# Four stack buffers in three attention phases, another order and placement of work in the first phase's 66-step loop, and four banks for its last sums

## The chip, the cores and the metric

The kernel runs on one core of a Trainium2 chip. The metric is device time in microseconds (us), the median of repeated runs. One profiled execution gives the rows shown here. TensorE (PE) does matmuls and transposes, VectorE (DVE) and ScalarE (ACT) elementwise work, GpSimd (POOL) a little of it and the gathers by index, SyncE (SP) issues most other DMAs.

## The reference: four layers of attention and feed-forward on x (8, 256, 256)

Eight phases follow each other, each with a barrier at its end: per layer an attention block and a feed-forward block, every one `x = x + block(layernorm(x))`. Two kinds matter here.

The first attention block (called m here, after its tiles) is an mLSTM form over 8 batches, 8 heads of 32:

```
pos_emb = rpe[hops]                                  # 256 x 256 table rows of 256
k_hop = einsum('bhvc,vmhc->bhvm', qh, pe)
C = (qk + k_hop) * D                                 # D = exp(log_D - max), causal
Cn = C / (normalizer + EPS);  h = Cn @ vh
hn = (h - mean) / sqrt(var + LN_EPS) * w + b         # per head
```

The attention blocks of layers 1, 2 and 3 are softmax attention with 16 heads of 16 over 256 keys; in layer 1 all heads share one key and value, gathered by an argmax:

```
att = softmax(einsum('bhqd,bhkd->bhqk', qh, kh) * scale)
y = einsum('bhqk,bhkd->bhqd', att, vh);  out = y @ Wc
```

## The kernel before, in words

**First phase (`phase_mlstm`).** `k_hop` needs, for each causal pair (v, m), one row of the table `rpe`. `hop_slots` cuts the pairs into 66 slots of at most four indirect DMAs (gathers) of 128 rows: tile (0,0) of queries and keys in slots 0 to 16, tile (1,0) in slots 17 to 48, tile (1,1) in slots 49 to 65. A diagonal tile packs two query rows into each gather and four such units into a slot; tile (1,0) has two units of two gathers in a slot. There are 258 gathers, issued by POOL into a ring of four slot buffers (`m_rows`).

One loop over `STEPS` steps is written out on each engine. At step i PE transposes slot i (`turn_rows`, L1845; ACT copies it, L2022), multiplies slot i-1 with the queries (`multiply`, L1866; ACT copies it, L2028) and transposes slot i-2 back (`turn_back`, L1879; DVE takes it into the hop tiles at `take`, L2128). POOL's gather for slot i waits until slot i-4 was turned. Other work hangs at steps given by tables of numbers:

- `QK_AT`: the q·k products of (part, pair of batches). A part is one of the three tiles.
- `PREP_AT`: per (part, batch) DVE makes a decay table (`prepare`, L2170 and for two of the parts L2173) from one that SP loads (L1717) into one of three buffers; ACT takes its exp (L1952). `MULT_AT`: DVE multiplies it in (`weigh`, L2184). `PV_AT`: PE forms the sums with the values (L1818).
- `POST_AT`: three pieces of the per-head normalisation of query tile 0 (`finish`), for two batches at a time.
- `UNIT_AT`: 24 "units" that prepare later phases: 16 of keys (8 batches for layers 2 and 3), 8 of values. For a key unit PE makes a projection (L1836), ACT takes its first bf16 part (`first_part`, L1991), DVE the rest (`rest_of`, L2194), ACT the second part (L1996), DVE the third (`third_part`, L2199), and ACT issues the store to DRAM (`store_keys`, L2001) two steps after the unit. There are two buffers, so unit u's `first_part` waits for the store of unit u-2. A value unit is a matmul (L1833), one copy (L2006) and a store (L2011) one step later.

After the loop come the sums of the last part for 8 batches: DVE weighs all eight, PE multiplies them into two banks in turn, DVE adds each sum to `U` (L2292), and after each four batches `finish` normalises and adds to x.

**Attention phases (`phase_attention`, layers 1 to 3).** They work batch by batch; one round of 16 heads is called a block here. In block b, head step s, PE makes the logits of (b, s), a product for the row maxima of block b+1 or b+2 (`piece_a`, L643; DVE reduces it, L858), and at given steps the projections of b+3 ("xT", "qp"), the sums (L687) and the end of b-1. `piece_a(b+2, 0)` stands at s = 8 of block b and needs the stacks of queries and keys of b+2: bf16 parts laid out in 96 rows, stored to DRAM and read back by SP (`store_q` L460, `stack_q` L475, `stack_k` L485). There are three buffers of them (`BUFS`), so `stack_k(b+3)` and `stack_q(b+3)` wait for all logits of block b. `stack_max` (L491) brings the maxima that block b+1 begins with. `normal` (layernorm output of b+4) stands at s = 10 and `tile_stats` (statistics for the next phase) with `add_out` at s = 11, both on DVE.

## Time and profile before

| what | us |
|---|---|
| median of three runs | 1877.35 (1867.07 to 1878.93) |
| profiled execution, whole | 1881.88 |
| its span on the core | 1879.6 |
| first phase, from 0 to about | 428 |
| its steps, from first gather 3.2 to the last `take` | 378.8 |
| attention of layer 2, blocks 0 to 7 | 1084.4 to 1249.9 |
| attention of layer 3, blocks 0 to 7 | 1457.1 to 1622.0 |

All rows are from this one execution. In rows of the timeline the columns are start, duration, engine, line, operation, out<-in, shapes, count, and in brackets how long the engine stood idle before it and what released it. An "x8" row is a merged run of eight instructions.

### The profile page before, as it was taken

To read this page: it belongs to the slowest core of one execution; us is meant where nothing else is said; L and a number is where in the kernel's file an instruction comes from. 1 tells how busy PE (TensorE), PEld (TensorE's weight loads), DVE (VectorE), ACT (ScalarE), POOL (GpSimd) and SP (SyncE) were. 2 spreads that over 40 slices of the span, in tenths; PEclk is the share of its full clock that TensorE was granted. 3 is DMA by queue.
4 is the path that set the end of the run, shared out by engine and by line. 5 is a ranking of instruction groups with operands and counts; after the bars stand their busy time and mean duration, and the time that the engine had idled before them with its cause. 6 is when DMAs were issued, how large, how long until landed. Compare 5 with 4: busy or idle time off the path is not lost. (4 is left out here: it accounts for less than half of the span.)

```text
span 1879.6 us, 27841 instructions
## 1 busy us (share of the span) xinstructions
PE 1503.2 (80%) x10272; PEld 1051.0 (56%) x10272; DVE 1072.2 (57%) x2614; ACT 646.5 (34%) x1232; POOL 511.3 (27%) x563
## 2 busy tenths in 40 slices
PE   5677777867899877989799578787994887859994
PEld 4566556764555545555588355555672555654552
DVE  6668866865545556666425576656435766552223
ACT  4445464611111113446224044451411444402331
POOL 7777777400000042220010222100002221004552
PEclk9878997857899887999699689886996899858997
DMA  6455647602000042231300635411126354272225
GB/s 188 118 147 170 183 124 202 166 1 73 1 1 1 0 65 44 44 52 20 118 1 1 117 78 86 78 35 34 41 72 122 76 85 78 76 242 65 81 79 170
DMA packets 146903, 156.66 MB, mean 83 GB/s; under 512 B 17835, under 2 KB 127060, under 8 KB 143572
## 3 DMA queue, kind: packets, MB, share of 16 engines
q1 hardware_dynamic: 113012, 99.56, 23.6%
q0 software_dynamic: 16896, 46.16, 8.4%
q10 hardware_dynamic: 16864, 9.18, 1.6%
q8 instruction: 84, 1.38, 0.3%
q14 instruction: 47, 0.39, 0.1%
HBM read 125.66 MB, written 28.44 MB: 82 GB/s over the span
## 5 line engine op out<-in xcount | busy, mean ns | idle before, releaser
L858 DVE TENSOR_REDUCE a_row_max<-banks 128x2 f32<-128x512 f32 x384 | 246.7, 684 | 135.5 <-PE banks L643 130.0
L1733 POOL DMA_INDIRECT m_rows<-in_L_xattn_rpe,m_idx x258 | 264.5, 1025 | 87.0 <-issue 76.2
L643 PE MATMUL banks<-a_k_stack,a_q_stack 96*128 96x256 bf16 x768 | 160.1, 302 | 69.3 <-DMA a_q_stack<-a_q_parts_dram 58.1
L789 ACT ACTIVATE a_probs<-banks 128x512 f32<-128x512 f32 x256 | 141.2, 598 | 150.0 <-PE banks L669 148.0
L558 POOL MEMSET a_v<- 128x2048 f32 (+1 forms) x3 | 3.8, 1274 | 605.0 <-POOLq L67 605.0
L643 PEld LDWEIGHTS banks<-a_k_stack,a_q_stack 96*128 96x128 bf16 x768 | 65.4, 104 | 152.0 <-DMA a_q_stack<-a_q_parts_dram 61.6
L1845 PE MATMUL banks<-all_ident,m_rows 128*128 128x128 f32 x516 | 80.2, 305 | 50.0 <-DMA m_rows<-in_L_xattn_rpe,m_idx 38.4
L155 PE MATMUL banks<-f_w,f_hT 128*128 128x512 f32 x256 | 113.5, 602 | 0.0
L687 PE MATMUL banks<-a_probs,a_v 128*32 128x256 f32 x1536 | 111.4, 411 | 2.1 <-ACT a_probs L789 1.4
L669 PE MATMUL banks<-a_q_stack,a_k_stack 99*128 99x256 bf16 x512 | 100.9, 285 | 10.3 <-DMA a_q_stack<-a_neg_max_parts 9.8
L1845 PEld LDWEIGHTS banks<-all_ident,m_rows 128*128 128x128 f32 x516 | 66.6, 159 | 62.8 <-DMA m_rows<-in_L_xattn_rpe,m_idx 46.3
L2429 PE MATMUL banks<-f_w_w,f_rows_and_slots 128*128 x188 | 96.6, 638 | 4.3 <-DVE f_rows_and_slots L2550 2.2
L787 ACT ACTIVATE a_probs<-banks 128x512 f32<-128x512 f32 x128 | 72.1, 598 | 72.7 <-PE banks L665 71.6
L230 DVE SCALAR_TENSOR_TENSOR all_x<-banks,f_route_lg,all_x 128x256 f32<-128x256 f32 x128 | 61.9, 484 | 53.1 <-PE banks L155 50.8
L2595 DVE TENSOR_TENSOR f_rows_and_slots<-f_rows_and_slots,banks 128x256 f32<-128x256 f32 x47 | 19.8, 422 | 124.6 <-ACT f_rows_and_slots L2487 124.6
L2022 ACT ACTIVATE m_rowsT<-banks 128x1024 f32<-128x1024 f32 (+2 forms) x66 | 66.4, 1007 | 70.5 <-PE banks L1845 70.4
L155 PEld LDWEIGHTS banks<-f_w,f_hT 128*128 128x128 f32 x256 | 50.5, 197 | 59.7 <-issue 49.1
L687 PEld LDWEIGHTS banks<-a_probs,a_v 128*32 128x32 f32 x1536 | 42.0, 114 | 46.3 <-issue 27.1
L591 PE MATMUL banks<-a_xT,a_w_q 128*128 128x256 f32 x192 | 60.4, 470 | 8.4 <-ACT a_xT L751 7.1
L309 POOL CAST a_q_parts<-a_qT 128x512 bf16<-128x512 f32 x20 | 12.2, 612 | 201.4 <-ACTq L760 172.5
L669 PEld LDWEIGHTS banks<-a_q_stack,a_k_stack 99*128 99x128 bf16 x512 | 50.6, 102 | 26.4 <-DMA a_q_stack<-a_neg_max_parts 10.8
L2506 POOL DMA_INDIRECT f_rows_and_slots<-f_rows,f_source x47 | 45.7, 972 | 69.7 <-DVE f_gate_of L2589 55.6
(414 smaller groups left out, 3139.1 us busy)
## 6 DMA issues: line engine op xcount, KB each, us to landing
m_decay<-m_neg_running_max SPq DMA_DIRECT2D x24, 512.0 KB, 6.2
a_k_stack<-a_k_parts_dram SPq DMA_DIRECT2D x96, 128.0 KB, 5.1
a_q_parts_dram<-a_q_parts SPq DMA_DIRECT2D x24, 384.0 KB, 3.0
a_q_stack<-a_q_parts_dram SPq DMA_DIRECT2D x64, 128.0 KB, 5.5
f_w_w<-in_L_ffn_w SPq DMA_DIRECT2D x32, 256.0 KB, 5.6
a_q_stack<-a_q_parts_dram SPq DMA_DIRECT2D x16, 384.0 KB, 7.7
m_rows<-in_L_xattn_rpe,m_idx POOLq DMA_INDIRECT x258
f_w_qkv<-in_L_ffn_Wqkv SPq DMA_DIRECT2D x8, 512.0 KB, 6.5
```

The source lines that it names most:

```text
L155: mm = pe.matmul(PS[:, RING[g % 3], :], hT[:, 1, k * S + t * P:k * S + t * P + P], w2[:, k, pair * 2 * D:(pair + 1) * 2 * D], start=(k == ...
L230: i = dve.scalar_tensor_tensor(x, PS[:, RING[g % 3], e * D:(e + 1) * D], lg[:, t, 2 * pair + e:2 * pair + e + 1], x, ALU.mult, ALU.add)
L643: mm = pe.matmul(ps[:, j * S:(j + 1) * S], Q[b % BUFS][0:ROWS, h + j, t * P:(t + 1) * P], K[b % BUFS][0:ROWS, 0 if shared_kv else h + j, : ...
L669: mm = pe.matmul(PS[:, n % RING0, m * S:(m + 1) * S], K[b % BUFS][:, h, m * P:(m + 1) * P], Q[b % BUFS][:, h, :], start=True, stop=True)
L687: mm = pe.matmul(PS[n * VW:(n + 1) * VW, 6 + quad // 2, (quad % 2) * S:(quad % 2) * S + S], V[:, b % V_BUFS, m, 0 if shared_kv else h, :], ...
L787: act.activation(probs[:, first:first + 2, m, :], PS[:, n % RING0, :].rearrange("p (h l) -> p h l", h=2), ACT.Exp).then_inc(exp_done, 1)
L789: act.activation(probs[:, h % 8, :, :].rearrange("p m s -> p (m s)"), PS[:, n % RING0, :], ACT.Exp).then_inc(exp_done, 1)
L858: dve.tensor_reduce(MX[:, b % 2, t, h:h + 2], bank(b, ("A", i)).rearrange("p (h m) -> p h m", h=2), AX.X, ALU.max).then_inc(emptied(b, ("A ...
L1733: pool.indirect_dma_start(out=rows[:, i % RING, j, :], out_offset=None, in_=io["L0_xattn_rpe"], in_offset=bass.IndirectOffsetOnAxis(ap=idx ...
L1845: mm = pe.transpose(PS[:, k, j * P:(j + 1) * P], rows[:, i % RING, j, k * P:(k + 1) * P], ident[:, :])
L2022: act.activation(rowsT[:, i % 2, :, 0:n], PS[:, 0:KD, 0:n], ACT.Copy).then_inc(s["rows_copied"], 1)
L2429: mm = pe.matmul(PS[:, j % 2, :], sT[:, j % 2, k * P:(k + 1) * P], w12[:, bass.ds(e, 1), k, :, :].rearrange("p a n h -> p (a n h)"), start ...
```

## The change

1. **Attention, all three layers.** `BUFS` is 4 for queries and keys too (values had four). In layers 2 and 3 SP issues `stack_k(b+3)` ahead of `store_q(b+3)` and `stack_max(b+1)`, and `stack_q(b+3)` after them. `normal` moves from s = 10 to s = 4, `tile_stats` from s = 11 to s = 15.
2. **First phase, order of slots.** Tile (1,1) comes second (slots 17 to 33) and tile (1,0), whole rows, last (slots 34 to 65).
3. **First phase, placement.** All 24 units stand in steps 36 to 59, one per step, with the value units in 39, 40, 45, 46, 51, 52, 57, 58; their weights get places of their own. Parts 0 and 1 are prepared, weighed and summed at steps spaced by 1.5 and 3, and the third product of `QK_AT` moves to steps 26 to 35. `POST_AT` moves to 38 and later.
4. **`prepare`.** For the two diagonal parts, two instructions over 128 x 1024 become eight over 128 x 128 with a scalar per head.
5. **Last sums.** The last eight sums take four banks in turn. The second half's `finish` has buffers of its own, and POOL does the last two operations (weight, add to x) for the first four batches.

```diff
-BUFS, V_BUFS = 3, 4
+BUFS = 4
-    NORMAL_AT = 10
+    NORMAL_AT, STATS_AT = 4, 15
@@ sync of phase_attention
             for b in range(B - 1):
                 if b + 3 < B:
+                    if not shared_kv:
+                        stack_k(b + 3)
                     store_q(b + 3)
                 stack_max(b + 1)
                 if b + 3 < B:
-                    if not shared_kv:
-                        stack_k(b + 3)
                     stack_q(b + 3)
@@ vector of phase_attention
-                            if b - 1 < CARRIED:
-                                wait_emptied(dve, b - 1, "pr")
-                                tile_stats(dve, st, X, work, (b - 1) * TT, b * TT)
+                    if 1 <= b <= CARRIED and s == STATS_AT:
+                        wait_emptied(dve, b - 1, "pr")
+                        tile_stats(dve, st, X, work, (b - 1) * TT, b * TT)
@@ hop_slots
-    for part, (tile, keys) in enumerate(((0, 0), (1, 0), (1, 1))):
+    for part, (tile, keys) in enumerate(((0, 0), (1, 1), (1, 0))):
@@ phase_mlstm
-    QK_AT = {... **{42 + 2 * r: (2, r) for r in range(4)}}
+    QK_AT = {... **{26 + 3 * r: (2, r) for r in range(4)}}
-        for part, first in ((0, 19 + 5 * b // 2), (1, 49 + 15 * b // 8)):
+        for part, first in ((0, 19 + 3 * b // 2), (1, 36 + 3 * b)):
             PREP_AT.setdefault(first, []).append((part, b))
             MULT_AT[first + 2] = (part, b)
             PV_AT[first + 4] = (part, b)
             if part == 1:
-                PREP_AT.setdefault(first + 4, []).append((2, b))
-            elif b % 2:
-                POST_AT.update({first + 6 + i: (b - 1, i) for i in range(3)})
+                PREP_AT.setdefault(first + 5, []).append((2, b))
+                if b % 2 == 0:
+                    POST_AT.update({first + 2 + i: (b, i) for i in range(3)})
-    UNIT_AT = [24, 26, 29, 31, 33, 34, 35, 36, 37, 38, 39, 40, 49, 50, 51, 52] + list(range(53, 61))
+    UNIT_AT = list(range(36, 60))
+    VALUES_AT = (39, 40, 45, 46, 51, 52, 57, 58)
+        def sums_bank(n):
+            last = len(PVS) - B
+            return FREE + 2 + n % 2 if n < last else FREE + (n - last + 2) % 4
@@ gpsimd of phase_mlstm
+            pool.wait_ge(s["half_ready"], 1)
+            x, h = by_batch[:, 0:4, 1, :], wide[:, 0].rearrange("p b h e -> p b (h e)")
+            st.step(pool.tensor_tensor(h, h, bc(lnw[:, None, :], [P, 4, D]), ALU.mult))
+            st.step(pool.tensor_tensor(x, x, h, ALU.add))
@@ prepare
-                i = dve.tensor_tensor(t, t, bc(of, [P, MH, P]), ALU.add)
-                if part != 1:
-                    st.step(i)
-                    i = dve.tensor_tensor(t, t, bc(cap[:, None, :], [P, MH, P]), ALU.min)
+                if KEYS[part] == QUERIES[part]:
+                    for h in range(MH):
+                        i = dve.scalar_tensor_tensor(t[:, h, :], t[:, h, :], of[:, h:h + 1], cap[:, :], ALU.add, ALU.min)
+                else:
+                    i = dve.tensor_tensor(t, t, bc(of[:, 0:MH, None], [P, MH, P]), ALU.add)
```

Three places show how it moves instructions. SP in the attention of layer 2, one block's round of DMA issues before and now:

```order
L460 DMA a_q_parts_dram<-a_q_parts 128x6x256
L491 DMA a_q_stack<-a_neg_max_parts 1x16x256 x3
L485 DMA a_k_stack<-a_k_parts_dram 16x4096 x6
L475 DMA a_q_stack<-a_q_parts_dram 48x4096
L475 DMA a_q_stack<-a_q_parts_dram 32x4096
L475 DMA a_q_stack<-a_q_parts_dram 16x4096
```

```order
L485 DMA a_k_stack<-a_k_parts_dram 16x4096 x6
L460 DMA a_q_parts_dram<-a_q_parts 128x6x256
L491 DMA a_q_stack<-a_neg_max_parts 1x16x256 x3
L475 DMA a_q_stack<-a_q_parts_dram 48x4096
L475 DMA a_q_stack<-a_q_parts_dram 32x4096
L475 DMA a_q_stack<-a_q_parts_dram 16x4096
```

The six key loads went from behind the maxima to the head of the round.

DVE in the loop of the first phase, around step 52 before (the last key units) and around steps 52 to 55 now:

```order
L2184 TENSOR_TENSOR m_hop_b<-m_hop_b,m_decay 128x1024
L2194 SCALAR_TENSOR_TENSOR banks<-banks,m_k_bias,m_qT 128x256 x2
L2128 TENSOR_TENSOR m_hop_a<-banks,m_hop_a 128x4x8x8 x2
L2199 TENSOR_TENSOR m_qT<-banks,m_qT 128x2x256
L2109 TENSOR_TENSOR m_q_block_diagonal<-m_qT,m_head_mask 128x256 x4
L2184 TENSOR_TENSOR m_hop_b<-m_hop_b,m_decay 128x1024
L2170 TENSOR_TENSOR m_decay<-m_decay,m_g_by_token 128x1024
L2194 SCALAR_TENSOR_TENSOR banks<-banks,m_k_bias,m_ln_b_and_parts 128x256 x2
```

```order
L2198 TENSOR_TENSOR m_hop_b<-m_hop_b,m_decay 128x1024
L2187 TENSOR_TENSOR m_decay<-m_decay,m_g_by_token 128x1024
L2208 SCALAR_TENSOR_TENSOR banks<-banks,m_k_bias,m_ln_b_and_parts 128x256 x2
L2141 TENSOR_TENSOR m_hop_a<-banks,m_hop_a 128x2x8x8 x2
L2213 TENSOR_TENSOR m_ln_b_and_parts<-banks,m_ln_b_and_parts 128x512
L2185 SCALAR_TENSOR_TENSOR m_decay<-m_decay,m_g_by_token,m_cap 128x128 x8
L2208 SCALAR_TENSOR_TENSOR banks<-banks,m_k_bias,m_qT 128x256 x2
```

Now the `take` of a late slot is half as wide (2 query rows instead of 4), and a diagonal `prepare` is eight small instructions.

DVE after the loop, where the first four batches' `finish` meets the next four sums, before and now:

```order
L2223 TENSOR_TENSOR m_rows<-m_rows,m_h_rstd 128x1024
L2224 TENSOR_TENSOR m_rows<-m_rows,m_ln_w 128x1024
L2225 TENSOR_TENSOR all_x<-all_x,m_rows 128x4x256
L2292 TENSOR_TENSOR m_weighted_v<-banks,m_weighted_v 128x272 x4
L2209 SCALAR_TENSOR_TENSOR m_norm<-m_weighted_v 128x32
```

```order
L2236 TENSOR_TENSOR m_h_rstd<-m_h_rstd,m_norm 128x32
L2237 TENSOR_TENSOR m_rows<-m_rows,m_h_rstd 128x1024
L2309 TENSOR_TENSOR m_weighted_v<-banks,m_weighted_v 128x272 x4
L2223 SCALAR_TENSOR_TENSOR m_norm<-m_weighted_v 128x32
L2224 TENSOR_TENSOR m_norm<-m_norm,m_floor_by_token 128x32
```

The multiplication by the weight and the addition to x left DVE there for POOL.

## Rows read from the trace of the kernel before

**Rows 1.** Busy time by stretch: stretch, length, PE, PEld, DVE, ACT, POOL, PEclk, DMA share, GB/s.
```profile
196.00:339.00 143.00, 109.86 (x1154) 90.10 (x1153) 97.73 (x195) 72.92 (x133) 105.08 (x104) 0.89 0.60 169
379.00:428.00 49.00, 27.86 (x128) 27.53 (x128) 34.26 (x66) 4.35 (x18) 0.00 (x0) 0.50 0.00 1
```
**Rows 2.** Groups by line, first phase: count, busy us, mean ns, idle before, releasers.
```profile
L1733 POOL DMA_INDIRECT m_rows<-in_L_xattn_rpe,m_idx x258 | 264.5, 1025 | 87.0 <-issue 76.2 <-PE banks L1845 8.7 <-DMA m_idx<-in_hop_rows 1.2
L2170 DVE TENSOR_TENSOR m_decay<-m_decay,m_g_by_token 128x1024 f32<-128x1024 f32 x24 | 29.3, 1222 | 6.1 <-DMA m_decay<-m_neg_running_max 4.5
...
L2223 DVE TENSOR_TENSOR m_xn<-m_xn,m_h_rstd 128x512 f32<-128x512 f32 x4 | 2.8, 692 | 0.1
```
**Rows 3.** Timeline: a DVE product, a gather beside it, and the last gather.
```profile
225.45 1.21 DVE L2184 TENSOR_TENSOR m_hop_a<-m_hop_a,m_decay 128x1024 f32<-128x1024 f32 x1
...
226.11 1.37 POOL L1733 DMA_INDIRECT m_rows<-in_L_xattn_rpe,m_idx  x1 [0.30 <-issue]
...
353.52 0.96 POOL L1733 DMA_INDIRECT m_rows<-in_L_xattn_rpe,m_idx  x1 [0.30 <-issue]
```
**Rows 4.** Timeline, PE: the turns of steps 36, 40, 41, 44, 60 and 65.
```profile
202.00 1.04 PE L1845 MATMUL banks<-all_ident,m_rows 128*128 128x128 f32 x8
...
227.51 1.07 PE L1845 MATMUL banks<-all_ident,m_rows 128*128 128x128 f32 x8 [1.61 <-ACT m_rowsT L2022]
...
239.37 1.92 PE L1845 MATMUL banks<-all_ident,m_rows 128*128 128x128 f32 x8
...
250.23 1.06 PE L1845 MATMUL banks<-all_ident,m_rows 128*128 128x128 f32 x8 [1.23 <-ACT m_rowsT L2022]
...
343.56 1.04 PE L1845 MATMUL banks<-all_ident,m_rows 128*128 128x128 f32 x8
...
368.78 0.63 PE L1845 MATMUL banks<-all_ident,m_rows 128*128 128x128 f32 x4
```
**Rows 5.** Timeline, one key unit's cycle and PE's work for a unit.
```profile
209.49 0.37 ACTq L2001 DMA_DIRECT2D a_k_parts_dram<-m_ln_b_and_parts  x1
212.97 0.84 ACT L1991 ACTIVATE m_ln_b_and_parts<-banks,m_k_bias 128x256 bf16<-128x256 f32 x2 [2.48 <-DMA a_k_parts_dram<-m_ln_b_and_parts]
214.61 0.88 DVE L2194 SCALAR_TENSOR_TENSOR banks<-banks,m_k_bias,m_ln_b_and_parts 128x256 f32<-128x256 f32 x2
219.35 1.97 PE L1836 MATMUL banks<-all_ctxT,m_qT 128*128 128x256 f32 x8
```
**Rows 6.** Timeline after the loop: weighing, the last sums, the last addition.
```profile
378.76 9.17 DVE L2184 TENSOR_TENSOR m_hop_a<-m_hop_a,m_hop_b 128x1024 f32<-128x1024 f32 x8
388.43 13.84 PE L1818 MATMUL banks<-m_v,m_hop_a 128*128 128x34 f32 x64 [1.29 <-DVE m_weighted_v L2292]
408.40 7.01 PE L1818 MATMUL banks<-m_v,m_hop_a 128*128 128x34 f32 x32 [6.14 <-DVE m_weighted_v L2292]
426.52 1.22 DVE L2225 TENSOR_TENSOR all_x<-all_x,m_rows 128x1024 f32<-128x1024 f32 x1
```
**Rows 7.** Waits in blocks 1 to 5, layer 2, then layer 3: us, times, longest.
```profile
PE banks L643 <- DMA a_q_stack<-a_q_parts_dram: 18.6, 5, 5.8
...
PE banks L643 <- DMA a_q_stack<-a_q_parts_dram: 18.2, 5, 5.8
```
**Rows 8.** Busy time by block, layer 2: blocks 1, 2 and 5.
```profile
1107.90:1130.20 22.30, 17.58 (x164) 12.09 (x162) 15.30 (x32) 11.71 (x24) 5.44 (x7) 1.00 0.54 90
1130.20:1154.20 24.00, 19.11 (x164) 12.72 (x162) 15.51 (x32) 11.74 (x24) 5.45 (x7) 0.93 0.52 84
...
1201.70:1224.60 22.90, 16.78 (x153) 10.87 (x151) 13.49 (x26) 10.29 (x21) 0.00 (x0) 0.85 0.45 71
```
**Rows 9.** Timeline, block 2 of layer 2: PE's two waits, the maxima's issue.
```profile
1142.53 0.61 PE L643 MATMUL banks<-a_k_stack,a_q_stack 96*128 96x256 bf16 x2 [3.40 <-DMA a_q_stack<-a_q_parts_dram]
...
1146.27 1.77 SPq L491 DMA_DIRECT2D a_q_stack<-a_neg_max_parts  x3
...
1151.26 0.63 PE L697 MATMUL banks<-all_ident,a_weighted_v 128*128 128x128 f32 x4 [1.49 <-DVE a_row_max L858]
```

More of the change, by code:

```diff
@@ L1792, in qk @@
                     pe.wait_ge(s["qk_taken"], n)
-                units = sum(1 for at in UNIT_AT if at < QK_STEP[n])
-                if units:
-                    pe.wait_ge(s["keys_split"], units)
                 before = sum(1 for at in PV_AT if at < QK_STEP[n])
@@ L2223, in finish @@
                     st.step(dve.tensor_tensor(h, h, bc(r[:, :, :, None], full), ALU.mult))
-                    st.step(dve.tensor_tensor(flat, flat, bc(lnw[:, None, :], [P, nb, D]), ALU.mult))
-                    st.step(dve.tensor_tensor(x, x, flat, ALU.add))
+                    if t == 1 and first == 0:
+                        dve.sem_inc(s["half_ready"], 1)
+                    else:
+                        st.step(dve.tensor_tensor(flat, flat, bc(lnw[:, None, :], [P, nb, D]), ALU.mult))
+                        st.step(dve.tensor_tensor(x, x, flat, ALU.add))
             GROUP_FIRST = [min(i for i in range(N) if SLOTS[i][0] == part) for part in range(3)]
@@ L2295, in _ @@
                     for piece in range(3):
-                        finish(1, b - 3, 4, wide[:, 0], wide[:, 1], piece)
+                        finish(1, b - 3, 4, wide[:, b // 4 * 2], wide[:, b // 4 * 2 + 1], piece)
 SLOT_TILES = 2 * B * TT + 16 - 1
```

94 lines of the change are left out of this document (50 added, 44 removed).

## Prediction

> **What bounds the kernel now.** I read the stages by windows first, then for each stage who waits last. The change touches four of the eight phases.
>
> In the first phase the loop was meant to run at the pace of POOL's gathers. A gather takes 0.95 us when nothing disturbs it and the next starts 0.30 later [rows 3], so 1.25 each and 5.0 per step of four. Over all 258 the mean is 1025 ns, and only 8.7 us of POOL's idle time is a wait for PE [rows 2]. The last gather ends at 354.5 [rows 3], but the slot it fills is turned only at 368.8 [rows 4]: PE, ACT and DVE are 14 us behind. They fell behind in the middle. Step 36 is turned at 202.0, step 60 at 343.6 [rows 4], 5.9 us per step where gathers need 5.0 to 5.3. In that stretch are steps with a key unit in a row (36 to 40), from 202.0 to 227.5, and 11.9 us for step 40 alone, and bare ones (41 to 44) at 3.6 [rows 4].
>
> A key unit's cycle shows why [rows 5]. The store is issued at 209.49, ACT stands 2.48 us until it lands and takes the first part of the next-but-one unit at 212.97: 3.5 us for the DMA, then 0.84, then DVE's 0.88, and only then the next store. That is 5.2 us at least per key unit, with every delay on DVE added to it.
>
> After the loop nothing hides anything: DVE weighs from 378.76, PE forms eight sums in pieces of 3.46 us (13.84 for four), and stands 1.29 and 6.14 us for a bank that DVE empties only after its `finish` [rows 6]. TensorE's granted clock there is 0.50 [rows 1], the lower level, 1.2 GHz. The phase's last addition ends at 427.7 [rows 6].
>
> In the attention of layers 2 and 3 each block from 1 to 5 has one PE wait for the stacks, 18.6 us in layer 2 and 18.2 in layer 3 [rows 7]. Block 2 is 24.0 us long, PE busy 19.11 [rows 8], idle 4.89: exactly the 3.40 for the stack and 1.49 for DVE's row maxima [rows 9]. So PE bounds these blocks, but for those two waits. DVE is busy 15.5 and ACT 11.7.
>
> **The change, part by part.**
>
> *Stacks.* In block b the key stack of b+3 was issued at the block's end, the query stack after it; both are needed at s = 8 of block b+1. In block 2 PE asked for them 8.9 us after the block's start and had them after 12.3 [rows 8, 9], keys and queries together. With four buffers the keys go out when block b begins, and the queries right behind the maxima, which are issued at 1146.27 and for 1.77 us, so at 1148.0. PE asks at 1154.2 + 8.9 = 1163.1, or 5 us sooner if blocks shorten: 10 to 15 us for half of the bytes that took under 12.3. All ten waits should go: -18.6 - 18.2 = **-36.8**. What is late next is PE itself. On SP's queue the store of q parts and the maxima now stand behind the key loads, but these are issued at the block's start, and the maxima 16 us later; that costs nothing.
>
> *Clock.* Block 1 had its wait at a granted clock of 1.00 and PE busy 17.58; block 2, same instructions, was at 0.93 and 19.11, after a wait of 3.40; block 5, with the longest wait (5.8), is at 0.85 [rows 7 to 9]. If the fall comes from the idle time before it, 1.53 us returns in each of six blocks at 0.93 and up to 0.15 x 22.9 = 3.4 in the two at 0.85: at most 16.0, at least nothing. I take 9.2 and half of the rest: **-12.6**.
>
> *`normal` and `tile_stats`.* They leave the place where PE waits 1.49 [rows 9] in four blocks of three layers: at most -18. But the same DVE work now lands at s = 4 and s = 15. With a block of about 19 us DVE is 82% busy, so I take **-4**, bounds -18 and +10.
>
> *Last sums.* Four banks remove both bank waits; PE forms all eight in one run, and DVE adds the first four while PE forms the others. -1.29 - 6.14 = **-7.4**. POOL's two operations are off the path: they may take until DVE's second `finish` ends, some 16 us later. The first `finish` needs 11.9 - 2.4 = 9.5 us, within PE's 13.84 for the other four sums, so DVE is ready in time. No gain is counted from a higher clock.
>
> *Order and placement in the loop.* Up to step 36 there are now 142 gathers instead of 145, -3.8 us if gathers set the pace; I keep step 36 at 198. Then 24 steps hold 24 units. Per step PE has at the full clock 1.04 to turn [rows 4], 1.1 for multiply and back (the rest of a bare step's work; estimate from bare steps of 3.1 to 3.6 that also wait for ACT), 1.97 for the unit [rows 5] and a third of a sum, which takes 3.46 at the lower clock [rows 6], so 0.6: 4.7. DVE: 97.7 us are busy in 196 to 339 [rows 1]; added are seven key units at 0.88 and 0.69 (11), two more normalisations of two batches, each 11.9 less seven wide operations at 1.22 - 0.69 [rows 2, 6], 8.2 (16), and about 5 for preparations; the half-wide `take` gives back about 6. That is 124 us, 5.2 per step. The key cycle asks 5.2 to 6.8, and 16 of 24 units are of keys; values skip DVE and stand where DVE normalises. Engines coupled in order never reach the largest of 4.7, 5.2 and 5.2 to 6.8: I take 6.0, the mean that the same stretch has now (5.9) with fewer units but wide tiles and a table wait (4.5 us, [rows 2]). Step 60 is then turned at 198 + 144 = 342. The last gathers follow turns by four slots: slots 64 and 65 need 2 x 5.0 and about 3 more, 355. From there to the first weighing I count 5 us instead of 10, as no preparation stands in the last steps. The weighing starts at 360 instead of 378.8: **-18.8**. Bounds: gathers alone, with no wait for PE, end 8 us earlier than now and give 353, so -26; 7.3 per step, the pace of one key cycle in two [rows 5], gives 390, so +11.
>
> *`prepare`.* 512 elements take 692 ns and 1024 take 1222 [rows 2], so 128 take about 295: eight are 2.36 us, less what consecutive ones overlap (eight of 1.21 weigh in 9.17, 0.07 each [rows 3, 6]), 1.8, against 2.44. It is in DVE's 5.2 already. The Trainium skill (VectorE: DVE Perf Modes, Rules for kernel authors) speaks against it: it advises to minimise the number of operations, since the drain between them comes regardless. By its formula for fp32 `tensor_tensor`, (N + 151)/0.96 ns, eight cost an estimated 2.33 us; the sum would stay as it is.
>
> Sum: -36.8 - 12.6 - 4 - 7.4 - 18.8 = -79.6. The profiled execution took 1881.9, so 1802; it stood 4.5 us above the median of its three runs. I carry about half of that over and say **1800** for the median.
>
> **Rivals.** 1% of this kernel is 19 us, about what a measurement of it can tell.
>
> *The key cycle wins (16%).* Steps 36 to 59 take 7.3 each, because 16 key units in a row of blocks repeat what 202 to 228 shows. For it: [rows 5], and the decay tables that load beside the stores. Against: units of values stand between. The loop term turns to +11: 1800 + 30 = 1830.
>
> *DVE takes PE's place in the attention blocks (13%).* DVE's 15.5 us in a 19 us block leave little, and PE has three banks for row maxima. If each of ten blocks loses 2.5 us, it is 1825. For it: the existing 1.49. Against: DVE waits for PE most of the time now.
>
> *Gathers are stretched (5%).* A gather beside a DVE product of two tiles took 1.37 instead of 0.95 [rows 3]. If all in steps 36 to 59 did, a step would need 6.7 and the loop would end 17 later: 1817. The Trainium skill (GPSIMD Engine Reference, Specifications) states such contention for DVE instructions with two SBUF inputs; by that rule the denser DVE stretch slows gathers, and the trace agrees with 1.37.
>
> *TensorE stays at 1.2 GHz through the units (3%), the slower side.* Step 40 to 41 took 11.9 us, with a turn of 1.92 instead of 1.04 [rows 4]. It happens if PE idles in each step for ACT. At 11.9 in all 24 steps the loop ends 142 us later than I say: 1942. It decides from 9.3 us per step (79 / 24 above 6.0) for no gain, 10.1 for slower by 1%. Against: clock 0.89 in the stretch [rows 1].
>
> *The waits move and nothing is gained (3%)*: the stacks wait for the q parts instead, 1870.
>
> **Numbers.** Forecast 60%. Its own range is 1778 to 1822: down to -96 (loop -26, clock -16, `normal` -10) with 5 us of spread between runs, up to where the clock gives nothing and the loop -10. Eight in ten need the first two rivals too: 1776 to 1838. Faster by over 1% (below 1858) has the forecast, the first three rivals: 0.93. Within 1%: 0.04. Slower: 0.03.
>
> **What would show it.** No PE wait on L643 for the stacks in blocks 1 to 5, blocks of 18.5 to 20 us at clock 1.00; slot 36 turned near 198, slot 60 near 342, slot 65 near 355, weighing from 360, eight sums in one run of 27.5 us, the phase's end near 401. It is wrong if steps 36 to 59 take over 6.8 us, if the attention blocks stay above 21, or if gathers' mean rises above 1.1 us.

## The result, and the profile after

The changed kernel takes 1807.27 us in the median (1805.45 to 1810.14, 4 runs), the kernel before 1873.23 us in the runs that stood beside it. The ratio is 0.9653, with an interval from 0.9626 to 0.9679. I had said 1800, with a range of 1776 to 1838. The profiled execution has a span of 1806.6 us against 1879.6, a difference of 73.0.

The attention blocks first. These are the busy times of blocks 0, 1, 2 and 5 of layer 2 in the changed kernel, in the columns of [rows 1]:

```profile
1058.40:1083.60 25.20, 22.68 (x148) 13.30 (x147) 20.12 (x42) 10.95 (x21) 5.45 (x7) 0.74 0.55 105
1083.50:1102.70 19.20, 18.02 (x163) 11.84 (x162) 15.23 (x28) 11.88 (x23) 5.44 (x7) 1.00 0.63 113
1102.70:1122.00 19.30, 18.12 (x164) 11.85 (x162) 16.12 (x32) 11.93 (x24) 5.44 (x7) 1.00 0.57 103
...
1159.40:1175.70 16.30, 15.73 (x153) 10.01 (x151) 14.23 (x30) 10.40 (x21) 0.00 (x0) 1.00 0.06 14
```

Against [rows 8], block 2 went from 24.0 to 19.3 us and block 5 from 22.9 to 16.3, and the granted clock is 1.00 in both. PE's waits in blocks 1 to 5 of layer 2 (columns as in [rows 7]) no longer name the stacks:

```profile
PE banks L643 <- DVE a_att L879: 1.7, 3, 0.6
PE banks L697 <- DVE a_row_max L858: 1.5, 5, 0.3
PE banks L46 <- DVE a_row_max L858: 0.9, 3, 0.3
```

The 18.6 us for the stacks are gone, and the wait of 1.49 per block has turned into several waits for DVE of 0.3 to 0.6. SP's queue in block 2 shows the new order, keys at the block's start (1102.21), the queries behind the maxima:

```profile
1102.21 2.62 SPq L485 DMA_DIRECT2D a_k_stack<-a_k_parts_dram  x6
1112.49 0.38 SPq L460 DMA_DIRECT2D a_q_parts_dram<-a_q_parts  x1
1116.17 1.77 SPq L491 DMA_DIRECT2D a_q_stack<-a_neg_max_parts  x3
1118.05 1.45 SPq L475 DMA_DIRECT2D a_q_stack<-a_q_parts_dram  x3
```

Now the first phase: PE's turns of steps 26, 36, 60 and 65 (with [rows 4]).

```profile
155.04 1.97 PE L1860 MATMUL banks<-all_ident,m_rows 128*128 128x128 f32 x8 [7.01 <-DMA m_rows<-in_L_xattn_rpe,m_idx]
...
213.58 1.09 PE L1860 MATMUL banks<-all_ident,m_rows 128*128 128x128 f32 x8
...
351.96 1.94 PE L1860 MATMUL banks<-all_ident,m_rows 128*128 128x128 f32 x8 [2.64 <-ACT m_rowsT L2037]
...
366.80 1.07 PE L1860 MATMUL banks<-all_ident,m_rows 128*128 128x128 f32 x8 [0.41 <-ACT m_rowsT L2037]
```

Steps 36 to 59 take 138.4 us, 5.77 each, but step 36 comes 11.6 us later than before. After the loop (with [rows 6]) DVE weighs, PE forms the eight sums in one run, POOL does its two operations, and the last addition ends at 414.25:

```profile
372.60 9.17 DVE L2198 TENSOR_TENSOR m_hop_a<-m_hop_a,m_hop_b 128x1024 f32<-128x1024 f32 x8
```
```profile
373.88 27.52 PE L1834 MATMUL banks<-m_v,m_hop_a 128*128 128x34 f32 x128 [2.19 <-DVE m_hop_a L2198]
```
```profile
397.79 2.35 POOL L1756 TENSOR_TENSOR m_rows<-m_rows,m_ln_w 128x1024 f32<-128x1024 f32 x1 [32.08 <-DVEq L2239]
```
```profile
413.02 1.23 DVE L2242 TENSOR_TENSOR all_x<-all_x,m_rows 128x1024 f32<-128x1024 f32 x1
```

The table puts the 73 us between the two profiles in their places. A layer is measured from its first softmax exponential to its last.

| stretch | before | after | difference | forecast |
|---|---|---|---|---|
| start to the first weighing | 378.8 | 372.6 | -6.2 | -18.8 |
| weighing to the last addition | 49.0 | 41.7 | -7.3 | -7.4 |
| layer 1, blocks 0 to 7 | 180.8 | 171.9 | -8.9 | } |
| layer 2 | 165.5 | 142.6 | -22.9 | } -53.4 |
| layer 3 | 164.9 | 142.7 | -22.2 | } |
| all else (FFN phases, prologues) | 940.7 | 935.2 | -5.5 | 0 |

The FFN phases of the last row are untouched, and 3.5 of its 5.5 us are scatter between executions for the most part: from the end of layer 3 to the program's end it was 257.6 and then 254.1, and kernels with untouched code there had 253.7 to 256.4.

### The profile page after: what moved, and what is told of

Same layout as the page of the kernel before. It is cut to its first block and busy times, and to the rows that moved or that the text cites. A ratio compares the mean times of both kernels' runs of the same rounds, so it can differ in the third digit from the quotient of the medians.

```text
span 1806.6 us, 27934 instructions
## 1 busy us (share of the span) xinstructions
PE 1476.2 (82%) x10272; PEld 1032.9 (57%) x10272; DVE 1071.4 (59%) x2708; ACT 645.9 (36%) x1232; POOL 521.1 (29%) x565
## 5 line engine op out<-in xcount | busy, mean ns | idle before, releaser
L1740 POOL DMA_INDIRECT m_rows<-in_L_xattn_rpe,m_idx x258 | 269.7, 1046 | 91.7 <-issue 73.7
L643 PE MATMUL banks<-a_k_stack,a_q_stack 96*128 96x256 bf16 x768 | 156.0, 295 | 36.2 <-DMA a_q_stack<-a_q_parts_dram 20.2
L1860 PE MATMUL banks<-all_ident,m_rows 128*128 128x128 f32 x516 | 82.0, 311 | 51.4 <-DMA m_rows<-in_L_xattn_rpe,m_idx 29.9
L687 PE MATMUL banks<-a_probs,a_v 128*32 128x256 f32 x1536 | 104.7, 391 | 2.1 <-ACT a_probs L789 1.4
L155 PEld LDWEIGHTS banks<-f_w,f_hT 128*128 128x128 f32 x256 | 50.0, 195 | 59.1 <-issue 48.9
L309 POOL CAST a_q_parts<-a_qT 128x512 bf16<-128x512 f32 x20 | 12.2, 610 | 195.2 <-ACTq L760 149.8
```

Of the source, the lines that this page charges most:

```text
L155: mm = pe.matmul(PS[:, RING[g % 3], :], hT[:, 1, k * S + t * P:k * S + t * P + P], w2[:, k, pair * 2 * D:(pair + 1) * 2 * D], start=(k == ...
L643: mm = pe.matmul(ps[:, j * S:(j + 1) * S], Q[b % BUFS][0:ROWS, h + j, t * P:(t + 1) * P], K[b % BUFS][0:ROWS, 0 if shared_kv else h + j, : ...
L687: mm = pe.matmul(PS[n * VW:(n + 1) * VW, 6 + quad // 2, (quad % 2) * S:(quad % 2) * S + S], V[:, b % BUFS, m, 0 if shared_kv else h, :], p ...
L1740: pool.indirect_dma_start(out=rows[:, i % RING, j, :], out_offset=None, in_=io["L0_xattn_rpe"], in_offset=bass.IndirectOffsetOnAxis(ap=idx ...
L1860: mm = pe.transpose(PS[:, k, j * P:(j + 1) * P], rows[:, i % RING, j, k * P:(k + 1) * P], ident[:, :])
```

## The experiments

The times of the kernel before beside them were 1869.99 (first four), 1871.15 (next four) and 1876.15 us (last four).

**1. The stacks alone.** In the kernel before:

```
-BUFS, V_BUFS = 3, 4
+BUFS, V_BUFS = 4, 4
...
             for b in range(B - 1):
                 if b + 3 < B:
+                    if not shared_kv:
+                        stack_k(b + 3)
                     store_q(b + 3)
                 stack_max(b + 1)
                 if b + 3 < B:
-                    if not shared_kv:
-                        stack_k(b + 3)
                     stack_q(b + 3)
```

Expected: 

> The kernel before with four stacks and the new issue order alone; NORMAL_AT, tile_stats and the whole first phase as before. My theory: the ten waits for the stacks (18.6 + 18.2 us) go, and with them the fall of the granted clock to 0.93 and 0.85 in blocks 2 to 5, since idle time before it is what brings it down: layers 2 and 3 together 42 to 50 us shorter, layer 1 unchanged within 1 us (it has no such wait), total 0.974 to 0.978 of before. The rival: the wait of 1.49 us for the row maxima is what holds the clock at 0.93 (layer 1, without stack waits, is at 0.93 too); then the blocks keep 0.93, PE busy stays at 19 us, and layers 2 and 3 gain 30 to 37 us.

Measured: 1829.82 us, ratio 0.9781 (0.9757 to 0.9805). Layers 2 and 3 took 140.0 and 145.0 us, together 45.4 less than before. Blocks 2 and 3 of layer 2:

```profile
1116.70:1136.00 19.30, 17.61 (x164) 12.02 (x162) 15.54 (x33) 11.64 (x23) 5.45 (x7) 1.00 0.58 104
1136.00:1155.30 19.30, 17.61 (x164) 12.02 (x162) 15.54 (x32) 11.64 (x24) 5.45 (x7) 1.00 0.56 108
```

The wait of 1.49 is still in these blocks, and yet the clock is 1.00. But in layer 3 of the same execution, blocks 1 and 2 with the same wait and none for the stacks:

```profile
1444.50:1465.70 21.20, 19.27 (x163) 12.53 (x163) 16.18 (x32) 11.63 (x24) 6.13 (x7) 0.92 0.60 111
1465.70:1485.30 19.60, 17.67 (x163) 12.00 (x163) 16.10 (x32) 11.65 (x24) 6.13 (x7) 1.00 0.54 102
```

Of the ten blocks 1 to 5 of the two layers, eight are at 1.00 here, where two were before. So the waits for the stacks had brought the clock down in most blocks, and the rival in its strong form falls, since the wait of 1.49 does not hold the clock at 0.93. But it does not leave it at 1.00 each time either: what decides between the two is not shown. The other edit matters here. In all nine kernels that have both edits the clock is 1.00 in every block from 1 to 5 of all three layers. Layers 2 and 3 are still as short (285.0) as in the changed kernel (285.3), for the other edit also costs something: block 0 of layer 2 takes 23.6 to 25.1 us with it and 21.8 to 23.4 without. Layer 1 took 176.9 instead of 180.8, where I had said within 1 us. Its blocks 1 and 4 were at 1.00, with the same waits; in the four kernels without the move of `normal` and `tile_stats` it took 176.9 to 180.8.

**2. The move of `normal` and `tile_stats` alone.**

```
-    NORMAL_AT = 10
+    NORMAL_AT, STATS_AT = 4, 15
...
-                            if b - 1 < CARRIED:
-                                wait_emptied(dve, b - 1, "pr")
-                                tile_stats(dve, st, X, work, (b - 1) * TT, b * TT)
...
+                    if 1 <= b <= CARRIED and s == STATS_AT:
+                        wait_emptied(dve, b - 1, "pr")
+                        tile_stats(dve, st, X, work, (b - 1) * TT, b * TT)
```

Expected: 

> The kernel before with NORMAL_AT 10 to 4 and tile_stats at step 15 alone. Layer 1 has no wait for the stacks and yet its blocks went from 180.8 to 171.9 us in the changed kernel. If the move of DVE's work did that (the wait of 1.49 gone, the clock from 0.93 to 1.00), layer 1 is 8 to 10 us shorter here too, and layers 2 and 3 gain little, 0 to 4 us each, since PE then asks for the stacks sooner and waits longer: total -8 to -17 us, 0.991 to 0.996. If my prediction's small term (-4 us) is right, the total is within 5 us of before and layer 1 needs another cause.

Measured: 1870.67 us, 0.9995 (0.9976 to 1.0014): nothing. Layer 1 took 172.9, 7.9 less, as expected; layer 2 was 165.1 and layer 3 169.8, 4.9 more. PE's waits in layer 2, blocks 1 to 5, and blocks 3 and 4:

```profile
PE banks L643 <- DMA a_q_stack<-a_q_parts_dram: 12.9, 5, 4.9
PE banks L643 <- DVE a_att L879: 1.7, 3, 0.6
```
```profile
1145.40:1169.10 23.70, 20.55 (x164) 13.05 (x162) 16.28 (x32) 11.89 (x23) 5.43 (x7) 0.86 0.50 85
1169.10:1192.80 23.70, 20.57 (x165) 13.54 (x164) 14.68 (x31) 11.80 (x24) 5.43 (x7) 0.86 0.47 85
```

The wait for the stacks is 12.9 instead of 18.6, but the clock is 0.86 instead of 0.93, PE needs 20.6 us for what took 19.1, and a block ends when the stacks let it. PE's idle time in such a block is smaller than before (3.1 us instead of 4.7), and the clock is lower all the same: the amount of idle time alone does not set it. What else does is not shown.

**3. The first phase alone.** The `phase_mlstm` of the changed kernel with the `phase_attention` of before.

Expected: 

> The first phase of the changed kernel with the attention blocks of before. If the parts add, the first phase ends 13.5 us sooner as in the changed kernel, with step 36 turned near 213.6, step 60 near 352, the weighing from 372.6, and nothing else changes: total -12 to -18 us, 0.990 to 0.994. The rival is that a part of the gain in the FFN phases (3.8 and 3.5 us between the two profiles) hangs on this phase: then those gain here too. If it does not, that part is scatter between executions and shows in no comparison of medians.

Measured: 1856.71 us, 0.9931 (0.9903 to 0.9959), -13.3 in medians. Step 36 was turned at 211.0, step 60 at 350.6, the weighing began at 372.0. This is the first phase's whole worth. From layer 3 to the end it took 254.3 us, like the changed kernel, so this part of the table's last row is no effect of attention.

**4. Logits of part 2 between the steps with sums.** In the changed kernel; ACT's `take_sums` also goes ahead of its `take_qk`.

```
-    QK_AT = {**{14 + r: (1, r) for r in range(4)}, **{18 + r: (0, r) for r in range(4)}, **{26 + 3 * r: (2, r) for r in range(4)}}
+    QK_AT = {**{14 + r: (1, r) for r in range(4)}, **{18 + r: (0, r) for r in range(4)}, **{25 + 3 * r: (2, r) for r in range(4)}}
```

Expected: 

> The changed kernel with the logits of part 2 formed at steps 25, 28, 31 and 34, between steps with sums, instead of 26, 29, 32 and 35, and ACT takes a sum before it takes logits. Theory: step 36 is turned at 213.6 instead of 198 since in steps 26, 29 and 32 PE forms logits and then a sum into the same banks, stands 2.3 us each time until ACT has taken the logits, and goes on at the lower clock. Then the three waits go and with them up to as much of slow work: step 36 near 200 to 206, weighing from 361 to 366, the kernel 6 to 11 us shorter than the changed one, 0.959 to 0.962 of before. The rival: landing rows (PE waited 7.01 us for them at step 26, and POOL's gathers are stretched by DVE's eight operations) set the pace; then step 36 stays at 210 or later and the kernel gains under 3 us.

The mechanism, in the changed kernel at step 26: PE forms the logits, ACT takes them from 161.10, and PE waits for this before the sum. PE and then ACT:

```profile
158.35 1.12 PE L1894 MATMUL banks<-all_ident,m_by_query 128*128 128x128 f32 x4
159.39 1.61 PE L1813 MATMUL banks<-m_qT,all_ctxT 32*128 32x128 f32 x32
163.31 3.19 PE L1834 MATMUL banks<-m_v,m_hop_a 128*128 128x34 f32 x16 [2.31 <-ACT m_hop_a L1958]
```
```profile
161.10 2.06 ACT L1958 ACTIVATE m_hop_a<-banks 128x512 f32<-128x512 f32 x4 [2.03 <-PE banks L1813]
```

Measured: 1804.05 us, 0.9628 (0.9599 to 0.9656). The three waits, 6.9 us in sum, are gone; from step 26 to 36 it took 54.2 us, where the changed kernel took 58.5. Seven kernels with the logits where the changed kernel has them took 54.9 to 59.1 for it, and the kernel of experiment 10, with this edit, 51.4: the edit helps, but these profiles give its size only roughly. Step 36 was at 208.7, between what the two theories said. Turn 26 itself was at 154.4, as late as ever. So this explains some 4 us of the lateness and not the part before step 26, and of the 4 us only some 3 arrive in the end, which the intervals cannot tell from none.

**5. Unit weights loaded later.** In the changed kernel:

```
-                if i == 24:
+                if i == 33:
```

Expected: 

> The changed kernel with the six loads of unit weights (128 KB each, issued at step 24, at 143.5 to 147.0 us) issued at step 33 instead. Theory A: these loads hold up the gathered rows. Rows that POOL has issued by 149.3 land for PE only at 155.0, PE stands 7.01 us at step 26, and the lower clock after it makes steps 26 and 27 slow. Then the wait at step 26 falls to under 3 us and step 36 is turned 5 us or more sooner than 213.6 (the same code in the kernel with the first phase alone had 211.0), the kernel 3 to 8 us shorter than the changed one. Theory B: the tables of decay (512 KB each, one per 1.5 steps instead of one per 2.5) hold them up; then the wait at step 26 stays over 4 us and the time within 3 us of the changed kernel, or the wait moves to step 34.

Measured: 1804.16 us, 0.9635 (0.9604 to 0.9665). Turn 26 was at 154.7, after a wait of 3.57 us that lies between what the two theories said, and 5.4 us after its last gather's issue, against 5.7 in the changed kernel; step 36 at 211.4, the same as in two runs without this edit (211.0 in experiment 3, 211.5 in experiment 7). It is 2.2 us sooner than in the changed kernel, where theory A wanted 5 or more. Theory A falls.

**6. An eighth of each table**, from the fourth on:

```
-                sync.dma_start(table[:, n % TABLES, :, :], src.to_broadcast([P, MH, P])).then_inc(spread[n % TABLES], 16)
+                heads = MH if n < TABLES else 1
+                sync.dma_start(table[:, n % TABLES, 0:heads, :], src[:, 0:heads, :].to_broadcast([P, heads, P])).then_inc(spread[n % TABLES], 16)
```

Expected: 

> The changed kernel with an eighth of each decay table loaded (one head's; the first three tables whole), so the values of the decay are wrong for seven heads, while all instructions of the engines stay. Theory B (tables hold up the rows): PE's waits for gathered rows at steps 23 to 27 shrink to the 0.5 to 2 us of the early steps, step 36 is turned at 205 or sooner, the weighing starts at 366 or sooner. Theory A: the wait at step 26 stays at 5 us or more. Theory C (neither: DVE's eight small operations per table stretch POOL's issue, gathers of 1.5 to 2.8 us at 127 to 149): gathers keep these lengths and step 36 stays past 210.

It leaves out the tables of seven of the eight heads. Measured: 1799.57 us in a single run. Up to step 36 nothing changed that lasts: rows at step 26 landed 3.0 us after the last issue instead of 5.7 (the kernel of experiment 9, with whole tables, had 3.0 too), and step 36 was still at 211.2. There theory B fails, and what C said came true. In the end, though, the weighing began as early as B had said. In the units' stretch it is different: step 60 at 339.4, so 128.2 us for 24 steps, 5.34 each, and the weighing at 363.9. First the changed kernel from 213.6 to 352, then this one from 211.2 to 339.4:

```profile
213.60:352.00 138.40, 109.78 (x933) 88.42 (x930) 114.72 (x299) 74.54 (x140) 102.51 (x100) 0.92 0.73 202
```
```profile
211.20:339.40 128.20, 108.84 (x932) 88.18 (x928) 113.20 (x296) 75.02 (x139) 98.95 (x97) 0.93 0.59 166
```

PE, DVE and ACT do the same work at the same clock; the mean share of the DMA engines is 0.59 instead of 0.73. The eight kernels with whole tables and the new order of slots took 5.68 to 5.85 per step, so 5.34 stands apart from them. ACT's waits for the units' stores fell from 53.7 to 35.6 us and PE's waits for ACT's copies of the rows from 19.4 to 4.4, while DVE waited for no table in either kernel. So the transfers that share the DMA engines with the tables take part in the pace of these steps, and the waits point at the stores.

**7. Two banks for the last sums.** In the changed kernel, GpSimd's part kept:

```
-            return FREE + 2 + n % 2 if n < last else FREE + (n - last + 2) % 4
+            return FREE + 2 + n % 2
```

Expected: 

> The changed kernel with the last eight sums in two banks as before, all else as changed (GpSimd ends half of x). My term: from the first weighing to the last addition it took 41.65 us in the changed kernel and 48.98 before; with two banks PE waits for DVE again before the third sum (1.3 us) and before the seventh (6.1), and the stretch is 47 to 49 us. The rival: GpSimd's two operations, taken from DVE, carry part of the 7.3 us; DVE then gets to the second half 2.5 us sooner and the stretch is 44.5 to 46.5.

Measured in a single run: the weighing starts at 369.68 and the last addition ends at 416.33, 46.7 us, between the 44.5 to 46.5 of the rival and the 47 to 49 of my term. PE's sums:

```profile
370.96 7.04 PE L1826 MATMUL banks<-m_v,m_hop_a 128*128 128x34 f32 x32 [2.19 <-DVE m_hop_a L2190]
379.35 13.84 PE L1826 MATMUL banks<-m_v,m_hop_a 128*128 128x34 f32 x64 [1.35 <-DVE m_weighted_v L2301]
396.98 7.01 PE L1826 MATMUL banks<-m_v,m_hop_a 128*128 128x34 f32 x32 [3.79 <-DVE m_weighted_v L2301]
```

The second wait is 3.79 instead of 6.14 [rows 6], since DVE is rid of two operations of 1.22 us. Of the 7.3 us, 5.0 come from the banks and 2.3 from GpSimd, taken in this order; four banks without GpSimd's part were not tried.

**8. Both attention edits, first phase as before** (the edits of 1 and 2 together).

Expected: 

> The kernel before with both changes in the attention blocks (four stacks with the new order, and the moved normal and tile_stats), first phase as before. Alone the stacks gave -40.2 us, the move +0.7, the first phase -13.3: together -52.8, where the whole change gave -62.7 against the same runs of before. Theory: the move pays only once the stacks are there early, since else the time comes back as a longer wait for them; then this kernel is at 1818 to 1823, 0.972 to 0.975. The rival: the three parts add and the rest is scatter between chips and executions; then it is at 1828 to 1832, 0.978 to 0.980.

Measured: 1814.36 us, 0.9711 (0.9671 to 0.9751). Alone they gave 40.2 and nothing (0.7 slower), together 56.8 in medians. By blocks the gain over the stacks alone is 4.7 us in layer 1 and 1.7 in layers 2 and 3, 6.4 in all; the rest of the difference lies in phases that neither edit touches. The layers say where the two edits meet. In layer 1, which has no stack waits, the move gives 4 us or more with the stacks or without. In layers 2 and 3 it costs 4.5 us alone and gives 1.7 once the stacks wait no more.

**9. A buffer of their own for the values.** In the changed kernel, the values' output goes to `iota` (written only after the loop), the two buffers of parts alternate by keys alone:

```
-        v_out = [first_half[:, 0, 2:6, :].rearrange("p (t a) v -> p t a v", t=TT), spare[:, 0:2 * D].rearrange("p (t a v) -> p t a v", t=TT, a=2)]
+        v_out = iota[:, :].rearrange("p (t a v) -> p t a v", t=TT, a=2)
...
-                    act.wait_ge(unit_stored[u % 2], 16 * (u // 2))
+                    act.wait_ge(unit_stored[NTH[u] % 2], 16 * (NTH[u] // 2))
```

Expected: 

> The changed kernel with a buffer of their own for the units of values (where iota is written later), so keys alternate between their two buffers whatever stands between, and a value no longer waits for the store of a key. Theory: in steps 36 to 59 ACT stands 53.7 us for unit stores (30.6 of them before taking values), turned rows wait behind it, and this sets 5.77 us per step. Then ACT's wait falls to 10 to 25 us, a step takes 5.3 to 5.5, the weighing starts 6 to 10 us sooner than in the changed kernel (372.6; 369.7 to 370.5 in other runs of the same code), the kernel is at 1796 to 1801. The rival: ACT's waits lie beside work of PE and DVE that takes as long (DVE busy 115 of 138 us), or rows are late; then a step stays over 5.65 and the time within 3 us of the changed kernel.

ACT's waits for stores in the units' stretch, first the changed kernel:

```profile
ACT m_qT L2021 <- DMA a_k_parts_dram<-m_qT: 18.3, 4, 5.9
ACT m_ln_b_and_parts L2006 <- DMA a_k_parts_dram<-m_ln_b_and_parts: 14.1, 3, 5.8
ACT m_ln_b_and_parts L2021 <- DMA a_k_parts_dram<-m_ln_b_and_parts: 12.3, 4, 4.8
ACT m_qT L2006 <- DMA a_k_parts_dram<-m_qT: 9.0, 4, 2.5
```

together 53.7 us, while PE waited

```profile
PE banks L1860 <- ACT m_rowsT L2037: 19.4, 9, 3.9
```

and then this one's ACT, and its PE:

```profile
ACT m_ln_b_and_parts L2007 <- DMA a_k_parts_dram<-m_ln_b_and_parts: 9.5, 2, 5.2
ACT m_qT L2007 <- DMA a_k_parts_dram<-m_qT: 9.0, 4, 2.4
ACT all_iota L2023 <- DMA a_values_dram<-all_iota: 8.2, 2, 4.7
```
```profile
PE banks L1861 <- DMA m_rows<-in_L_xattn_rpe,m_idx: 9.7, 4, 4.0
PE banks L1861 <- ACT m_rowsT L2039: 6.3, 3, 3.3
PE banks L1895 <- DVE m_hop_a L2143: 4.2, 3, 3.2
```

Measured: 1806.9 us, 0.9637 (0.9602 to 0.9672). ACT waits 26.7 us for stores instead of 53.7, and a step takes 5.68 us instead of 5.77. PE waits 6.3 us for ACT's copies, but 9.7 for the rows themselves. The rival holds: the wait moved, the time stayed. (The stretch began 9.0 us sooner here than in the changed kernel, with the same code up to step 36, and the weighing 5.2 us sooner; in the medians nothing of it is left.)

**10. Edits 4 and 9 together.**

Expected: 

> The changed kernel with both edits that helped or may help: the logits of part 2 at steps 25, 28, 31, 34 (alone 1804.05) and the values' own buffer. If the two stretches (steps 20 to 36, steps 36 to 59) are separate, the gains add: 1793 to 1798. If the sooner start of step 36 only lengthens the waits after it, since the loop's end is set by the gathers, which cannot end before about 350, it is no better than the better of the two.

Measured: 1806.32 us, 0.9634 (0.9599 to 0.9669). Step 36 was at 205.6, 8.0 us sooner than in the changed kernel, and the weighing at 370.3, 2.3 sooner: steps 36 to 59 took 5.84. The earlier start of the units is given back in their stretch, where PE was busy 117.7 us instead of 109.8 for the same work, at a granted clock of 0.87 instead of 0.92. This is not a rule: in experiment 12 the start was 8.4 us sooner and the weighing 9.9.

**11. Four buffers, old order.** The kernel before with only `BUFS, V_BUFS = 4, 4`.

Expected: 

> The kernel before with four stack buffers and the old issue order (keys and queries both behind the maxima at a block's end). It asks which half of the edit gives the 40 us. If the buffer does it alone: 768 KB behind the maxima have 15 us until PE asks, where they took at most 12.3, so the waits go to under 0.5 us each and the time is that of the four stacks with the new order, 1827 to 1833. If the order is needed (the two loads land later than 15 us after the issue), 1 to 3 us of wait remain per block, the clock stays low after them, and it is at 1840 to 1855.

Measured: 1830.35 us, 0.9748 (0.9707 to 0.9789), not to be told from the kernel with the new order as well. Layers 2 and 3 took 289.5 us, 4.5 more than with it; waits of 0.77 to 1.81 us for the stacks were left in four blocks, such as

```profile
1192.38 0.39 PE L643 MATMUL banks<-a_k_stack,a_q_stack 96*128 96x256 bf16 x2 [0.77 <-DMA a_q_stack<-a_q_parts_dram]
```

I had said under 0.5 us for each. The fourth buffer does nearly all; the 4.5 us are of the size by which two such layers differ in one execution (140.0 and 145.0 in experiment 1).

**12. A diagonal table's preparation with one SBUF tensor instead of two:**

```
-                        i = dve.scalar_tensor_tensor(t[:, h, :], t[:, h, :], of[:, h:h + 1], cap[:, :], ALU.add, ALU.min)
+                        i = dve.tensor_scalar(t[:, h, :], t[:, h, :], of[:, h:h + 1], 0.0, ALU.add, ALU.min)
```

This leaves out the mask of the future positions.

Expected: 

> The changed kernel with eight tensor_scalar operations in place of the eight scalar_tensor_tensor of a diagonal table: one tensor read from SBUF instead of two (the mask is left out, so the decays of future positions are wrong). Theory C: DVE's operations with two SBUF tensors stretch POOL's gathers (beside the eight they take 1.15 us on average, at most 2.83), POOL needs 37.4 us instead of 31.3 for the 24 gathers up to step 26, and with them the loop is late from there. Then gathers beside the eight take 0.95 to 1.0, step 26 is turned at 150 or sooner (155.0, 152.5 to 155.5 in other runs), step 36 at 206 to 208. Against it: if the operation only becomes shorter and the gathers stay at 1.15, the rows are late for another reason. The operation may be faster in itself; a gain that comes with unchanged gathers is that.

DVE's eight and POOL's gathers beside them, in the changed kernel:

```profile
141.40 2.19 DVE L2185 SCALAR_TENSOR_TENSOR m_decay<-m_decay,m_g_by_token,m_cap 128x128 f32<-128x128 f32 x8
```
```profile
140.34 0.95 POOL L1740 DMA_INDIRECT m_rows<-in_L_xattn_rpe,m_idx  x1 [0.30 <-issue]
141.59 2.83 POOL L1740 DMA_INDIRECT m_rows<-in_L_xattn_rpe,m_idx  x1 [0.30 <-issue]
144.72 0.94 POOL L1740 DMA_INDIRECT m_rows<-in_L_xattn_rpe,m_idx  x1 [0.30 <-issue]
```

and in this one:

```profile
139.47 1.72 DVE L2185 TENSOR_SCALAR m_decay<-m_decay,m_g_by_token 128x128 f32<-128x128 f32 x8
```
```profile
138.88 0.94 POOL L1740 DMA_INDIRECT m_rows<-in_L_xattn_rpe,m_idx  x1 [0.30 <-issue]
140.12 0.95 POOL L1740 DMA_INDIRECT m_rows<-in_L_xattn_rpe,m_idx  x1 [0.30 <-issue]
```

Measured in a single run: 1800.05 us. Of the gathers that lie for more than half of their time beside such an operation the mean is 0.97 us (18 of them) instead of 1.13 (26). The last gather of step 26 was issued by 143.6, step 26 turned at 149.2, step 36 at 205.2, the weighing began at 362.7. The point does not rest on one run: with the eight operations the last gather of step 26 was out at 146.7 to 149.8 (eight kernels), with the two wide ones of before at 143.9 to 145.5 (five kernels). It is not clean either. In the kernel before, gathers beside the wide preparations have the same mean of 1.13 (24 of them), so short operations are not shown to be worse than wide ones; what this profile shows is that those with one SBUF tensor disturb less. The tables are also prepared more densely than before (one per 1.5 steps instead of 2.5 in steps 20 to 26), the new operation is shorter (300 ns against 346, 7.7 us over all 128), and the kernel of experiment 9, whose code is the same up to step 36, came to 149.7 and 204.6 with gathers stretched by less. The two wide operations at the new density were not tried.

## Why the prediction was right, and where it was not

**Stacks and clock: right in the waits, the clock's term 4.0 too large.** I had -36.8 for the waits and -12.6 for the clock, 49.4 in layers 2 and 3; between the profiles it is 45.1, and 45.4 with this edit alone. The waits are gone, the clock is 1.00 in blocks 1 to 5. PE's busy time in these blocks fell by 4.2 us in layer 2 and 4.4 in layer 3, 8.6 where I had 12.6 (9.5 with the stacks alone). Block 0 even became longer, by 1.7 us in layer 2, with the clock at 0.74; this comes with the move of `normal`, not with the stacks (experiment 1). I gave idle time as the cause of the fall, from three blocks. Experiment 1 shows that the clock rises in most blocks when these waits go, but its layer 3 and experiment 2 show that idle time is not all of it, and the rest stays open. Of the edit, the order of the queue was worth 4.5 us at most, where my argument leaned on it.

**`normal` and `tile_stats`: right by accident.** I took -4, spread over three layers. It gave 7.9 to 8.9 us in layer 1 alone (171.4 to 172.9 us in the ten kernels with it, 176.9 to 180.8 in the four without), and little or nothing in layers 2 and 3, where DVE's new places made PE wait in smaller pieces (DVE is busy 16.1 of 19.3 us). Block 2 of layer 1, before and after:

```profile
776.80:804.50 27.70, 24.61 (x180) 15.45 (x178) 19.09 (x44) 12.27 (x22) 7.12 (x9) 0.93 0.30 44
```
```profile
755.60:781.70 26.10, 22.96 (x180) 14.80 (x178) 18.78 (x44) 12.21 (x24) 7.09 (x9) 1.00 0.33 47
```

The 1.6 us are PE's busy time, at 1.00 instead of 0.93, with the wait of 1.49 in the first gone (1.20 remains as a wait at another place, and PE is idle for 3.1 us of the block as before). I had left the clock out of this term. The step that failed is "at most -18, I take -4": layer 1, whose clock hung on this, and layers 2 and 3, whose clock hung for the most part on the stacks, should have had terms of their own. That the attention phases come out at -54.0 for -53.4 is luck: 4.3 us too much for the stacks and the clock, 4.9 too little for this move. The rival that DVE takes PE's place in the blocks did not come about: 19.3 us, where I said 18.5 to 20.

**Last sums: right.** -7.3 against -7.4, the eight in one run of 27.5 us. But I had priced GpSimd's part at nothing, and it is worth 2.3 where the banks are two.

**The loop: 12.6 us too much, the largest miss.** I had four steps in it. "Step 36 at 198" was wrong by 15.6 us; "6.0 per step" was 5.77, 5.6 us better over 24 steps; "about 3 more" after step 60 was 1.8 too little, and "5 instead of 10" before the weighing 0.8. The sum of these is the 12.6. The first rested on gathers that set the pace up to step 36 at an unchanged length, fewer by three. Two things broke it. PE formed logits and a sum into the same banks in steps 26, 29 and 32, and waited 2.3 us for ACT each time: some 4 us (experiment 4). I had gone through steps 36 to 59 and not through what the change moves into steps 20 to 35. The rest was there before step 26, which was turned at 155.0 instead of 147.6: POOL needed 37.4 us instead of 31.3 from step 20 to 26, with gathers stretched up to 2.83 us. I gave that to the rival of stretched gathers, at 5%, in steps 36 to 59. There it did not happen: what the gathers took over 0.95 each is 7.0 us in sum, against 7.6 before. In steps 20 to 26 it is 7.3 us against 1.3. The Trainium skill (GPSIMD Engine Reference, Specifications) names DVE instructions with two SBUF inputs as what contends with GpSimd. Experiment 12 agrees, in one profile: 1.13 us beside two such inputs, 0.97 beside one.

**`prepare`: the estimate from the page was nearer.** I said 1.8 us for the eight; they take 2.19. The formula of the Trainium skill (VectorE: DVE Perf Modes, The TRN2 errata) gave an estimated 2.33. My error was in the single operation: it takes 0.346 us (mean of 128), where I had 0.295 from wider ones. The 0.07 that I took off for each was not too much, since one starts 0.262 us after the other, an overlap of 0.085. The page's formula, which is for `tensor_tensor`, makes an estimated 0.29 of one; eight times that leaves the overlap out, so its nearness is in part two errors that offset each other.

**The key cycle.** The rival at 7.3 us per step did not come, though ACT did wait 53.7 us for stores. Experiment 9 took half of it away and the pace stayed (5.68), experiment 6 took DMA traffic away and the pace fell to 5.34. I had counted PE, DVE and the store cycle as what can set the pace and left the DMA engines' load out. Which transfer's landing decides (rows, stores or tables) is open: it was not separated.

**The median.** Between the profiles it is 73.0, between the medians of the runs 66; the profiled execution before took 1881.9, 8.7 above the median as it now stands, and the one after 1808.35, 1.1 above its own. And of the 73.0, 5.5 us lie outside the parts that I had priced, mostly scatter, and hide part of the loop's miss. The four kernels that change one more thing and leave nothing out (4, 5, 9 and 10) have ratios of 0.9628 to 0.9637, but their intervals overlap 0.9626 to 0.9679. No version here is shown to beat the changed kernel.

## What to carry to other kernels

When a wait goes that stood in a chain of PE's work, look at the granted clock in the rows beside it: of the 22.9 us that a layer gained here, 4.2 were work done at a better clock. An edit can pay in one phase and cost in another as long as a larger wait stands there (here 7.9 us won in layer 1 and 4.5 lost in layers 2 and 3, and nothing lost once the stacks waited no more), so edits to one chain have to be priced in order and phase by phase. When a table moves work, go through the steps that receive it and not only the stretch that it is meant for, bank by bank and engine by engine; and ask of each new operation what it does to its neighbour engine, not only how long it takes.
